# A tuned state-space and LoRA kernel: V products moved apart from their injections, rounding shared with ScalarE, parameter chains interleaved, weight in three parts

### What does this kernel compute?

```
K = 2 * einsum('hn,hnl->hl', Ct, exp(dtA[:, :, None] * arange(L))).real     # 64 heads, 64 modes, L = 1024
y = irfft(rfft(x, 2L) * rfft(K, 2L))[..., :L] + x * D[:, None]              # causal convolution
x = x + y * (arange(L) < length[:, None])                                   # 32 x 64 x 1024
x = x + einsum('bti,oi->bto', x, W) + b + 2 * (x @ A[slot]) @ B[slot]       # slot: per batch
```

### What does the change do?

TensorE's program puts make_v of groups 4 and 5 between two direct products, that of group 6 before the last output product of group 3, and one direct product of group 1 ahead of make_v of group 7. ScalarE adds the rounding constant for groups 5, 1, 6 and 7, with a negative sine scale, and VectorE takes the fraction of these in one operation. Independent operations are put between the dependent ones of the parameter chains, and magnitude(2) goes ahead of the coefficients. The sum of the bias moves from GpSimd to VectorE behind the last scan. The second half of the weight is loaded in two parts; its high parts are split in another order, and the low parts are made before x1_early. The rows of K for the direct groups are stored from SyncE's queue, and the mask is made later.

```diff
+    c[:, C_ROUND] = ROUND
...
+        W_PARTS = ((0, 4), (4, 6), (6, 8))
+        split_at = {g: n for n, g in enumerate((2, 3, 0, 1, 4, 5, 6, 7))}
+        BY_ACT = (5, 1, 6, 7)
...
+            def store_rows(q):
+                u = k_at[q] % 2
+                sp.wait_ge(krow_ready, k_at[q] * 3 + 3)
+                for k in range(4):
+                    sp.dma_start(kdir[q * G + k:q * G + G:4, Q:Q + L].rearrange("s (d j) -> d s j", d=ND),
+                                 krow[u][32 * k:32 * k + ND]).then_inc(k_stored[u], 16)
...
+            store_rows(0)
...
+            sp.wait_ge(y_ready, y_at[1, 2] + 1)
+            load_w(1)
             sp.wait_ge(y_ready, y_done(1))
-            load_w(1)
+            load_w(2)
...
             direct(0, 0)
+            make_v(4, 3)
             direct(0, 1)
-            make_v(4, 3)
             inject(4)
             make_k(4, 4)
             direct(0, 2)
+            make_v(5, 4)
             direct(0, 3)
-            make_v(5, 4)
             inject(5)
             make_k(5, 5)
             make_k_direct(1, 5)
             outputs(2)
-            outputs(3)
+            outputs(3, range(0, 3))
             make_v(6, 6)
+            outputs(3, range(3, YQ))
             inject(6)
             make_k(6, 6)
+            direct(1, 0)
             make_v(7, 7)
             inject(7)
             make_k(7, 7)
-            for r in range(YQ):
+            for r in range(1, YQ):
                 direct(1, r)
             outputs(4)
             outputs(5)
...
+            def rounded(q):
+
+                act.wait_ge(turn_ready, gen_at[q] + 1)
+                if q in (1, 6):
+                    act.wait_ge(k_made, k_at[0 if q == 1 else 1] + 1)
+                if q == 7:
+                    act.wait_ge(y_ready, y_done(2))
+                act.activation(pows[PB[q]][:, :, 1:NJ], turn[gen_at[q] % 3][:], ACT.Identity,
+                               bias=cst[:, C_ROUND:C_ROUND + 1]).then_inc(whole_ready, 1)
+
             def sines(q):
                 act.wait_ge(frac_ready, gen_at[q] + 1)
-                act.activation(turn[gen_at[q] % 3][:], turn[gen_at[q] % 3][:], ACT.Sin, scale=TWO_PI).then_inc(sin_ready, 1)
+                act.activation(turn[gen_at[q] % 3][:], turn[gen_at[q] % 3][:], ACT.Sin,
+                               scale=-TWO_PI if q in BY_ACT else TWO_PI).then_inc(sin_ready, 1)
...
+            sines(2)
+            turns(0)
             act.wait_ge(lag_args, 2)
             act.activation(lag_arg[:], lag_arg[:], ACT.Sin, scale=TWO_PI).then_inc(lag_act, 1)
-            sines(2)
-            turns(0)
             turns(3)
             copy_v(2)
             sines(0)
@@ -697,59 +725,74 @@
             k_rows(0)
             sines(3)
             copy_u(2)
+            turns(5, range(0, 4))
             copy_v(3)
             sines(4)
             copy_u(3)
             k_rows(2)
             k_rows(3)
-            turns(5)
+            turns(5, range(4, G))
+            rounded(5)
             take_y(0, 0)
+            copy_v(4)
             sines(5)
             take_y(0, 1)
-            copy_v(4)
             copy_u(4)
             turns(1)
+            rounded(1)
             k_rows(4)
+            turns(6)
+            take_y(0, 2)
+            copy_v(5)
             sines(1)
-            take_y(0, 2)
-            turns(6)
+            turns(7)
             take_y(0, 3)
-            copy_v(5)
             copy_u(5)
             k_rows(5)
-            turns(7)
+            k_rows(1)
+            rounded(6)
             take_y(2, 0)
             take_y(2, 1)
+            sines(6)
             take_y(2, 2)
-            k_rows(1)
-            sines(6)
             take_y(2, 3)
+            rounded(7)
             take_y(3, 0)
             take_y(3, 1)
             take_y(3, 2)
+            copy_v(6)
+            sines(7)
             take_y(3, 3)
-            sines(7)
-            copy_v(6)
             copy_u(6)
             k_rows(6)
+            take_y(1, 0)
             copy_v(7)
             copy_u(7)
             k_rows(7)
-            act.wait_ge(bias_ready, 1)
-
-
             act.wait_ge(pows_ready, NG)
             act.wait_ge(v_made, 2 * (NG - ND_DIR))
-            for r in range(YQ):
-                take_y(1, r)
-                split_w(r)
+            take_y(1, 1)
+            split_w(2)
+            split_w(3)
+            take_y(1, 2)
+            take_y(1, 3)
             for r in range(YQ):
                 take_y(4, r)
-            for r in range(YQ):
-                take_y(5, r)
-            for r in range(YQ):
-                take_y(6, r)
-                split_w(4 + r)
+            take_y(5, 0)
+            take_y(5, 1)
+            split_w(0)
+            take_y(5, 2)
+            split_w(1)
+            take_y(5, 3)
+            split_w(4)
+            take_y(6, 0)
+            split_w(5)
+            take_y(6, 1)
+            split_w(6)
+            take_y(6, 2)
+            split_w(7)
+            take_y(6, 3)
+            act.wait_ge(bias_ready, 1)
             act.activation(b_stk[1][ones_rows, :], b_stk[0][ones_rows, :].bitcast(F32), ACT.Copy).then_inc(bias_ready, 1)
...
+            def fraction_of_rounded(q):
+
+                dve.wait_ge(whole_ready, gen_at[q] + 1)
+                dve.scalar_tensor_tensor(turn[gen_at[q] % 3][:], pows[PB[q]][:, :, 1:NJ], -ROUND,
+                                         turn[gen_at[q] % 3][:], ALU.add, ALU.subtract).then_inc(frac_ready, 1)
 
...
+            dve.wait_ge(act_param, 1)
+            om_made = mark(dve.tensor_scalar(om, tanh, -1.0, 1.0, ALU.mult, ALU.add))
+            dve.wait_ge(dve_step, lag1)
+            lag2 = mark(dve.scalar_tensor_tensor(lag_turn[:, 2, :], freq[:, 0:HD], float(Q), lag_turn[:, 1, :],
+                                                 ALU.mult, ALU.subtract))
+            dve.wait_ge(two_c, 3)
+            den_made = mark(dve.reciprocal(den, den))
+            dve.wait_ge(dve_step, om_made)
+            om_made = mark(dve.reciprocal(om, om))
+            dve.wait_ge(dve_step, lag2)
+            lag1 = mark(dve.tensor_tensor(lag_arg[:, 1], lag_turn[:, 2, :].unsqueeze(2).to_broadcast([P, HD, ND]), lags,
+                                          ALU.mult))
+            dve.wait_ge(dve_step, om_made)
+            em_made = mark(dve.scalar_tensor_tensor(em1, tanh, 2.0, om, ALU.mult, ALU.mult))
+            mark(dve.scalar_tensor_tensor(wr, wr, 2.0, den, ALU.mult, ALU.mult))
+            w_made = mark(dve.scalar_tensor_tensor(wi, wi, 2.0, den, ALU.mult, ALU.mult))
+            dve.wait_ge(dve_step, lag1)
+            lag0 = mark(dve.tensor_scalar(lag_arg[:, 0], lag_arg[:, 1], 0.25, None, ALU.add))
+            magnitude(2)
...
             powers(3)
-            make_mask()
             whole(4)
...
             def beside_a(d, after):
                 if (d, after) == (2, 0):
-                    whole(5)
-                    fraction(5)
+                    fraction_of_rounded(5)
                 if (d, after) == (2, 1):
                     rotation(5)
                 if (d, after) == (3, 0):
                     magnitude(5)
                 if (d, after) == (3, 1):
                     powers(5)
-                if (d, after) == (4, 0):
-                    whole(1)
-                    fraction(1)
+                if (d, after) == (4, 1):
+                    fraction_of_rounded(1)
                 if (d, after) == (5, 0):
                     magnitude(1)
-                if (d, after) == (5, 1):
+                if (d, after) == (6, 0):
                     powers(1)
 
             def beside_b(d, after):
-                if (d, after) == (1, 0):
-                    whole(6)
-                    fraction(6)
                 if (d, after) == (1, 1):
+                    fraction_of_rounded(6)
+                if (d, after) == (2, 0):
                     rotation(6)
-                if (d, after) == (2, 0):
                     magnitude(6)
                 if (d, after) == (2, 1):
                     powers(6)
                 if (d, after) == (3, 0):
-                    whole(7)
-                    fraction(7)
+                    fraction_of_rounded(7)
+                    rotation(7)
                 if (d, after) == (3, 1):
-                    rotation(7)
+                    magnitude(7)
                 if (d, after) == (4, 0):
-                    magnitude(7)
-                if (d, after) == (4, 1):
                     powers(7)
 
             def beside_c(d, after):
+                if (d, after) == (1, 0):
+                    make_mask()
                 if (d, after) == (2, 0):
                     for g in range(4):
                         eye_w(g)
                 if (d, after) == (4, 0):
-                    low_w(0)
+                    low_w(2)
                 if (d, after) == (5, 0):
-                    low_w(1)
+                    low_w(3)
 
             scan(0, beside_a)
             scan(1, beside_b)
```

(99 more changed lines are left out.)

24 lines of the change are left out of this document (3 added, 21 removed).

### Where does the old version spend its time?

The page is one execution under the profiler, slowest core; times in us unless marked ns, Lnnn a source line. Parts: engine busy times, 40 slices in busy tenths (PEclk is TensorE's granted clock), DMA queues, the critical chain, the costliest instruction groups (busy, mean ns, idle before and its releaser), DMA issues.

```text
span 355.8 us, 5516 instructions
## 1 busy us (share of the span) xinstructions
PE 329.7 (93%) x1884; PEld 273.9 (77%) x1884; DVE 275.5 (77%) x443; ACT 131.6 (37%) x237; POOL 8.1 (2%) x19
## 2 busy tenths in 40 slices
PE   0898989988799999798999999999999999999996
PEld 0676989977699999776777877877787787778774
DVE  6999999999989960899966966876696688669620
ACT  5977656764543346711222112202211220221111
POOL 0400300000000000000000000000000000000000
PEclk9999999999989999999999999999999999999999
DMA  7901976004944375204342333224223232423011
GB/s 246 394 2 39 320 218 257 2 0 135 408 173 148 111 274 149 88 2 138 98 145 77 103 118 104 102 88 147 74 103 118 93 113 90 147 76 101 29 59 59
DMA packets 23452, 45.83 MB, mean 129 GB/s; under 512 B 2748, under 2 KB 13452, under 8 KB 22158
## 3 DMA queue, kind: packets, MB, share of 16 engines
q1 hardware_dynamic: 23026, 45.30, 37.3%
q10 hardware_dynamic: 412, 0.35, 0.3%
HBM read 37.15 MB, written 8.50 MB: 128 GB/s over the span
## 4 chain that ended last, share of the span: by engine, by line
PE 78%; DVE 15%; issue 4%; DMA 2%; ACT 1%; DVEq 0%
PE psU L575 17%; PE psU L579 16%; PE psU L563 16%; PE psY L471 9%; PE psU L428 4%; PE psY L501 3%; PE psY L506 3%; PE psY L569 2%; PE psV L414 2%; PE psU L583 2%; DVE pows L848 1%; DVE pows L840 1%; DMA window<-kdir 1%; PE psY L519 1%; PE psU L482 1%
## 5 line engine op out<-in xcount | busy, mean ns | idle before, releaser
L773 ACT ACTIVATE res<-psU 128x512 f32<-128x512 f32 x32 | 19.1, 598 | 137.1 <-PE psU L583 137.1
L579 PE MATMUL psU<-w_lo,xs_hi 128*128 128x512 f32 x256 | 64.8, 395 | 0.0
L563 PE MATMUL psU<-w_hi,xs_hi 128*128 128x512 f32 x256 | 62.5, 395 | 2.0 <-ACT xs_hi L791 2.0
L575 PE MATMUL psU<-w_hi,xs_lo 128*128 128x512 f32 x256 | 64.0, 402 | 0.0
L563 PEld LDWEIGHTS psU<-w_hi,xs_hi 128*128 128x128 f32 x256 | 47.9, 187 | 13.9 <-issue 2.3
L575 PEld LDWEIGHTS psU<-w_hi,xs_lo 128*128 128x128 f32 x256 | 46.9, 188 | 13.3 <-issue 3.2
L579 PEld LDWEIGHTS psU<-w_lo,xs_hi 128*128 128x128 f32 x256 | 48.2, 188 | 11.5
L471 PE MATMUL psY<-x,window 128*128 128x256 f32 (+7 forms) x256 | 37.5, 307 | 0.1
L471 PEld LDWEIGHTS psY<-x,window 128*128 128x128 f32 x256 | 36.3, 191 | 1.6 <-issue 0.8
L1120 DVE COPY h_sum<-psY 32x128 f32<-32x128 f32 x16 | 4.4, 278 | 42.2 <-PE psY L569 42.2
L1089 DVE TENSOR_TENSOR zt<-x,mask 128x1024 f32 (+1 forms) x15 | 30.0, 1997 | 0.4
(11 more groups left out here) (138 smaller groups left out, 398.0 us busy)
## 6 DMA issues: line engine op xcount, KB each, us to landing
x<-xT SPq DMA_DIRECT2D x8, 1024.0 KB, 9.9
window<-kdir SPq DMA_DIRECT2D x16, 512.0 KB, 5.6
xt<-xB SPq DMA_DIRECT2D x16, 512.0 KB, 3.4
out<-res SPq DMA_DIRECT2D x32, 256.0 KB, 2.0
w_raw<-wT SPq DMA_DIRECT2D x2, 2048.0 KB, 11.7
toep<-kpad SPq DMA_DIRECT2D x6, 512.0 KB, 7.4
a_raw<-loraA SPq DMA_DIRECT2D x32, 64.0 KB, 1.8
b_raw<-loraB SPq DMA_DIRECT2D x32, 64.0 KB, 2.1
```

The costliest lines, as they stand in the source:

```text
L563: pe.matmul(acc[:, cols], xs_hi[u][:, c, :], w_hi[:, c, cols], start=(c == 0), stop=False)
L575: pe.matmul(acc[:, cols], xs_lo[u][:, c, :], w_hi[:, c, cols], start=False, stop=False)
L579: pe.matmul(acc[:, cols], xs_hi[u][:, c, :], w_lo[:, c, cols], start=False, stop=False)
```

### How long did it take before?

| | before |
|---|---|
| median of 3 runs | 355.97 us (355.88 to 358.85) |
| profiled execution | 357.62 us, span 355.8 us |
| PE busy | 329.7 us, 93% |
| DVE busy | 275.5 us, 77% |
| ACT busy | 131.6 us, 37% |
| POOL busy | 8.1 us, 2% |
| DMA | 45.83 MB, 129 GB/s |

### Did it help?

The kernel now needs 2.5% less time.

The changed kernel takes 348.26 us (median of 4 runs, 347.80 to 349.14) against 356.67 us of the kernel before in the same comparison (4 runs, 355.88 to 358.85). The ratio is 0.9749, with a 95% interval of 0.9711 to 0.9787: 2.5% faster, 8.4 us. The profiled execution took 349.14 us with a span of 347.3 us, 8.5 us less than the 355.8 us before.

A forecast was written before the change was run, and what follows sets the result against it. TensorE was taken to set the time, with only holes in the 166 us before the second tile able to give: 1.5 + 4.5 + 1.0 + 2.2 = 9.2 us, so 346.8 us, range 343.0 to 351.5.

The forecast's parts named there:

- Start: Up to the first powers and V products: interleaved dependent operations return 1.5 us, from waits of 0.45 and 1.22 us.
- Middle: Direct products before the tiles: exposed copies of V, group 7's powers and late output copies; 4.5 of 6.3 us return.
- VectorE's relief: Middle: four roundings of 0.69 us off VectorE and a product of 1.22 instead of 3.38 us make powers timely.
- Lower clock: Behind the longest hole, clock 0.75 for 6.7 us; V product plus injection 6.9 instead of 5.3 us; 1 us returns.
- Entry to the tiles: First tile: weight remainders delay xs_lo and h, TensorE loses 0.49 and 1.77 us; done early, 2.2 us return.
- The way to a slower kernel: Between 70 and 100 us: ScalarE's roundings and sines stall TensorE on output buffers, 10 us, giving 357 us; slower 0.03.

The follow-up runs named there:

- the last two runs: Two follow-up runs, among them the order of V products alone in the kernel before (354.06 us); the kernel before took 357.21 us beside them.

### Why the prediction held, and where its terms were off

The main cause of the gain is the order of the V products on TensorE, with the places of their copies on ScalarE. With the old order put back, and everything else changed, the kernel took 354.11 us instead of 348.26 us, and at the first output product of group 4 its lead over the kernel before was 1.79 us instead of 9.64 us. With the order alone in the kernel before the time fell from 357.21 to 354.06 us, and the lead there was 5.07 us, 1.6 us of it by a stretch at the lower clock that lies in the first tile instead. Between the first direct product and that output TensorE stood idle for 6.43 us before, 1.19 us after the whole change, 6.78 us with the old order put back and 3.53 us with the order alone. So the order by itself closes 2.9 us of pauses, and the rest needs the other parts beside it: with the order alone TensorE still waited 1.28 us for x of group 1, 1.22 us for a scan of VectorE and 0.96 us for an output copy. The other way round, ScalarE's moved angles stand in the way of the old order, so putting that back costs more than the order is worth alone.

The forecast was 346.8 us, in a range of 343.0 to 351.5 us; 348.26 us were measured. Its sum was 9.2 us against 8.4 us, but that is partly luck: the start came near in size for a wrong reason, the middle was too small, the stretch at the lower clock moved instead of going, and a new wait was missing.

- **Start, 1.5 us forecast.** It was said that the warm-up products hold the first V product near 23.8 us, so that the gain of the interleaved chains shows only in two waits behind it, of 0.45 and 1.22 us. That step was wrong. In the kernel before the warm-up ended at 23.09 us, and the V product waited 0.79 us more, until VectorE's powers were done at 23.79 us. With the chains interleaved the powers were done at 22.41 us and the V product began at 22.85 us: 1.04 us came where none was forecast, and the two waits behind gave 0.65 us. Together with small differences that made 1.8 us at the first direct product (39.27 instead of 41.09 us), so the size was right by luck. With the chains put back the V product began at 23.90 us again, 2.1 us behind its warm-up, and the kernel took 351.35 us.
- **Middle, 4.5 us forecast of 6.3 us of holes.** That V products before their injections expose ScalarE's copy was right, the size was not. The lead grew by 7.8 us between the first direct product and the first output of group 4: TensorE's pauses there fell from 6.43 to 1.19 us, 5.2 us, and its busy time by 2.6 us, of which 1.6 us is the lower clock of the kernel before (V product and injection took 6.9 us there, 5.3 us after). The fear for which 1.8 us were kept back, that ScalarE's sines would hold output copies, came to one wait of 0.55 us for an output copy and one of 0.64 us for ScalarE's rows of K.
- **What VectorE's relief does.** The forecast put the timely powers down to the four roundings taken off VectorE and to the bias sum taken off GpSimd. That step failed as a cause. With the roundings put back on VectorE the injection of group 7 began 0.15 us later and no V product waited for powers. With the order alone, without any relief, group 7's powers ended at 97.09 us, as late as in the kernel before (97.14 us), and its V product, at 98.42 us, did not wait for them. The relief counts later: with the roundings back the hole behind the last scan grew from 1.51 to 2.55 us, and the kernel took 350.36 us. The bias sum on GpSimd did slow a product of VectorE from 1.22 to 3.38 us. The Trainium skill states a reason for such a delay in "SBUF — State Buffer", section "Who interferes with whom": a VectorE instruction with two inputs in SBUF and a GpSimd instruction that reads SBUF lock each other out of a shared pair of ports. The trace agrees: GpSimd's sum ran from 37.22 to 40.47 us, and the product, issued at 38.17 us, ended at 41.55 us. But TensorE did not wait for VectorE there in the kernel before: the next V product, at 50.31 us, came without a pause. Its one wait for VectorE in the middle, 1.96 us on group 7's powers, went with the order alone, and there the missing relief may show in the wait of 1.22 us for a scan; which part of the change removes that wait was not tested.
- **Lower clock, 1.0 us forecast.** In the profiled executions nothing came back in sum; the stretch moved. Before, it followed a pause of 1.96 us at 97 us and stretched V product and injection; after, it fell into the first tile, behind a pause of 1.97 us, and stretched its first pass from 4.00 to 5.54 us. The other three timed executions of the changed kernel show a granted clock of 1.0 and spans of 346.0 to 346.6 us instead of 347.3 us. Four of 13 executions of the kernel before, beside the last two runs, also show 1.0, and took 355.50 to 356.02 us. Against these the three (347.80 to 348.41 us) are some 7.6 us faster, so by this estimate, across two comparisons, about 0.8 of the 8.4 us is clock after all.
- **Entry to the tiles, 2.2 us forecast.** In the profiled execution it measured 0.6 us: the first tile took 14.08 instead of 14.70 us. The waits of 0.49 and 1.77 us did go, but the 1.54 us at the lower clock came in their place. The 0.49 us was misread: it was a wait of TensorE's weight load, and between the products it left 0.06 us. The size was right all the same where the clock allowed it: with the old order of V put back and the low parts of the weight early, the first tile ran at a granted clock of 1.00 and took 12.54 us, 2.16 us less than before, nearly all of it by the wait for h_stk. With the low parts of the weight late again the kernel took 350.01 us, and only 0.35 us of waiting for h_stk came back, since the slow first pass hid the rest.
- **Missing: a new wait.** The bias sum went behind the last scan, and ScalarE's split of the first weight part waits for it (2.52 us), with an output copy queued behind. TensorE stood 1.51 us at 128 us, and the lead fell from 9.64 to 7.87 us. With the sum made earlier, in the last scan, that hole was gone, the way from the output of group 4 to the first tile took 28.13 instead of 29.91 us, and the span was 346.3 us instead of 347.3 us. The forecast did not ask who waits for the moved sum.
- **The way to a slower kernel** that the forecast feared most was that ScalarE, with four more roundings and in-order sines, makes TensorE stall by 10 us. ScalarE did gain 3.6 us of work, but the copies of V had been placed ahead of it. How near this was is seen with the old order: there ScalarE's angles of 3.17 us ahead of one copy made a hole of 3.37 us. By the Trainium skill ("TensorE: Matmul & The Clock Gate", section "Architectural detail: the array is 16× 32×32, not 1× 128×128") ScalarE's queue is strictly first in, first out; the trace agrees, as the copy began at 68.25 us, behind the angles and an output copy, though the V product had ended at 65.55 us.

### What carries over to other kernels?

When a product's result goes through another engine before the next product can use it, put independent work of TensorE, longer than that copy, between the two, and then look at what stands ahead of the copy in the other engine's program: here the two orders together were worth 3.2 us alone, and 5.9 us (4.5 us in the traces) beside the other parts, where the old place of one copy, behind moved angles, made a hole of 3.37 us. When an operation is moved off a crowded place, list who waits for it and what is queued behind that waiter; a 1.2 us sum cost 1.5 us of TensorE only by its new place. Look at the clock of the timed executions before medians of parts are added up: put back one at a time, order, chains, roundings and low parts cost 5.9, 3.1, 2.1 and 1.8 us by the medians, 12.9 us for a change worth 8.4 us. In the spans of the profiled executions, all with a stretch at the lower clock, they cost 4.5, 2.7, 1.2 and 0.8 us, 9.2 us for 8.5 us.

### What was not expected of the hardware?

- In the profiled executions the lower clock moves rather than vanishes. Each of the eight profiled kernels has such a stretch, with a mean granted clock of 0.50 to 0.65 in its lowest slice of 2.5 us, and it costs about 1.3 to 1.6 us where the same pass can be compared (3.28 against 2.03 us, 3.61 against 2.02 us); but it lies at different places: at 98 us before, 145 us after, 70 us with the old order (behind the pause of 3.37 us), 160 us with the order alone, and two of them, at 24 and 148 us, with the chains put back. Each came behind a pause of TensorE of 1.8 to 3.4 us; yet the pause of 1.97 us ahead of the first tile in the kernel before was followed by a clock of 1.00, and so was the pause of 2.55 us at 129 us with the roundings back on VectorE. What decides it is left open.
- The same 44 records of warm-up took 12.76, 12.50, 11.65 and 11.45 us in four traces, with the same instructions. This costs time only where the first real product follows at once: with the bias sum made earlier the warm-up began 0.19 us later and took 12.18 us, and the V product began 0.73 us later than in the changed kernel, but in the kernel before, with 12.76 us, the V product waited 0.79 us beyond it.
